# Second-half rank blocks of a sparse key table, read by VectorE from PSUM instead of from an fp16 copy in SBUF

## The chip, the cores and the metric

One core of one Trainium2 chip runs the whole program. The metric is the device time of one execution in microseconds, as the median of several runs. Five engines run their own instruction streams and meet at semaphores: TensorE (PE), VectorE (DVE), ScalarE (ACT), GpSimd (POOL, which here issues only indirect gathers) and SyncE (SP, which issues plain transfers).

## The reference

A small audio tower of nine layers runs over 16 independent inputs ("pictures") of 250 x 64; after the first layer each has T = 242 tokens of 64 channels. The layer that the change touches is a memory with product keys, the step after the third attention:

```python
q = (x @ Wq_pk).reshape(b, n, P, HEADS, DIM_KEY).transpose(2, 0, 1, 3, 4)
sim = jnp.einsum('pbnhd,pkhd->pbnhk', q, pk_keys)
scores, idx = jax.lax.top_k(sim, PK_TOPK)
idx0 = idx[0]
idx1 = idx[1] * NUM_KEYS
...
final_scores, pk_idx = jax.lax.top_k(score, FINAL_TOPK)
...
k = jnp.einsum('bnhk,bnhkd->bnhd', kv_scores, keys_table[ind])
v = jnp.einsum('bnhk,bnhkd->bnhd', kv_scores, values_table[ind])
```

For each token and each of 8 heads the best 16 of 64 x 64 key pairs are chosen, and the weighted rows of two tables of 4096 rows per head are summed.

## The kernel before

The kernel works through the 16 pictures in a pipeline of turns. Turn k runs the front of picture k (`front_tensor`, `front_vector`, `front_scalar`: token window, attention, experts, key choice), the table sums and head attention of pictures before it, and the back layers of picture k - 3. Each engine's program is written out by hand in order; there is no scheduler. A `Count` object hands out semaphore values and spreads row sums over the turn.

The 8 heads of the memory go two ways. Six (`GATHERED`) are fetched: POOL gathers 128 rows with each of 182 indirect transfers a picture (L1135, indices in `idxT`, written by DVE at L746), and PE sums them (L1162, in `sum_rows`), with ScalarE taking the sums away (`keep_sums`). Two (`DENSE`) read the whole table: for each of 32 tiles PE spreads scores and ranks, DVE masks (L1202), and PE multiplies by the table (L1467). A key pair belongs to a token if the number of its candidate is among the chosen; that is encoded as a rank for each of the 64 first keys (the first half) and each of the 64 second keys (the second half).

Making these ranks is the work around the change. At the end of a turn (`turned_tensor`) PE spreads the picked keys by three matmuls (L1575): into bank 4 the 16 x 8 first keys, into bank 6 the second keys, into bank 1 the number of places that count. Each result is 128 partitions by 484 columns (two heads by 242 tokens) in fp32. ScalarE copies all three as fp16 into `picked` (L982); PE waits for that, sums what rows are due, and starts the next turn with the matmuls of the token window (L1008, L1013, banks 0 to 2). DVE starts the next turn with `hot_vector`: for each of 8 groups of 8 keys it makes two blocks of 128 x 484 in fp16, one of the first half (L1236: where the picked first key is this partition's code, the number) and one of the second half (L1233: where the picked second key is the code, the constant rank). The code and the constant rank are scalars per partition, read from `const_sb`. The 16 blocks go through four places of `hot`, so the fifth waits until PE has used the first. PE (`placed_tensor`, L1439) adds the 16 blocks into bank 4 by a matmul each, after the window matmuls. ScalarE takes bank 4 away as `ranks` (L988), and PE goes on with the window scores (L1023), for which DVE waits at L541, then with row sums (L1156, L1162) and, after a layer norm on DVE, with L1033.

Bank 6 is next written by the back layers, which stand after the placing in PE's order.

Of the kernel before, what the change touches and what calls it, by code (L numbers as in the profile page):

```python
# [8 lines left out]
T = T_IN - WIN + 1  # L9
# [9 lines left out]
DENSE = 2  # L19
# [111 lines left out]
def tower(nc, x, xT, w64, w128, extra, lattice, pk_q, pk_k, rows, const, half, table, blocks, out):  # L131
    fp32, u32, fp16 = mybir.dt.float32, mybir.dt.uint32, mybir.dt.float16
    ALU, ACT, AX = mybir.AluOpType, mybir.ActivationFunctionType, mybir.AxisListType
# [10 lines left out]
    with ctx:  # L144
# [46 lines left out]
        picked = pr_all[:].rearrange("p i t -> p (i t)").bitcast(fp16).rearrange("p (n t) -> p n t", n=4)  # L191
        hot = prT_all[:].rearrange("p i t -> p (i t)").bitcast(fp16).rearrange("p (n t) -> p n t", n=4)
# [28 lines left out]
        ps = [psum[:, i] for i in range(8)]  # L221
# [13 lines left out]
        def K(name, parts=P):  # L235
            a, b = pconst[name]
            return const_sb[0:parts, a:b]
# [298 lines left out]
        def front_vector(dve, seen, b):  # L536
            h = h4[b % 4]
            hot_vector(dve, seen)
            dve.wait_ge(s_tok_score, seen(s_tok_score))
            score = ps[3][0:P, 0:2 * WIN].rearrange("p (t s) -> p t s", t=2)  # L540
# [363 lines left out]
        def front_scalar(act, seen, b):  # L904
# [73 lines left out]
            nc.scalar.activation(mixT, ps[1][0:n_cand + 2 * PK, 0:DENSE * T], ACT.Copy)  # L978
            nc.scalar.activation(score_hi[:], ps[0][:, 0:DENSE * T], ACT.Copy).then_inc(s_score_hi, 1)
            act.wait_ge(s_spread, seen(s_spread))  # L980
            for n, bank in enumerate((4, 6, 1)):
                last = nc.scalar.activation(picked[:, n], ps[bank][:, 0:DENSE * T], ACT.Copy)  # L982
            last.then_inc(s_picked, 1)

# [236 lines left out]
        def hot_vector(dve, seen):  # L1221


            if not seen.dense:
                return
            dve.wait_ge(s_picked, seen(s_picked))
            for n in range(16):
                block, second = divmod(n, 2)
                code = K("code", 128)[:, block:block + 1]
                if seen(s_placed, 1) > 4:  # L1230
                    dve.wait_ge(s_placed, seen(s_placed, 0) - 4)
                if second:
                    nc.vector.tensor_scalar(hot[:, n % 4], picked[:, 1], code, K("rank", 128), ALU.is_equal, ALU.mult)\  # L1233
                        .then_inc(s_hot, 1)
                else:
                    nc.vector.scalar_tensor_tensor(hot[:, n % 4], picked[:, 0], code, picked[:, 2], ALU.is_equal, ALU.mult)\  # L1236
                        .then_inc(s_hot, 1)

        def outs_vector(dve, seen, b):
# [463 lines left out]
        with nc.Block() as block:  # L1703
# [15 lines left out]
            @block.vector  # L1719
            def _(dve):  # L1720
                seen = Count()
                setup_vector(dve)
                for k in TURNS:
                    seen.turn(k)
                    if 4 <= k < B:
                        dve.wait_ge(s_stored, 16 * (k - 3))
                    if k < B:
                        front_vector(dve, seen, k)
                    else:
                        hot_vector(dve, seen)  # L1730
                        for slot in range(SLOT_COUNT):
                            back_vector(dve, seen, slot)
                        mixed_vector(dve, seen, k - 1)
                    if seen.heads:
                        outs_vector(dve, seen, k - 2)

            @block.scalar
            def _(act):
                seen = Count()
                for k in TURNS:  # L1740
                    seen.turn(k)
                    if k < B:
                        front_scalar(act, seen, k)
                    else:
                        ranks_scalar(act, seen)
                        if k == B:
                            keep_sums(act, seen, seen.take(HELD))
                        for slot in range(SLOT_COUNT):
                            back_scalar(act, seen, slot)
                            if k == B + 1 and slot % 3 == 2:  # L1750
                                keep_sums(act, seen, seen.take(1))
                        heads_scalar(act, seen, k - 1)
                    keep_sums(act, seen, seen.rest())
# [123 lines left out]
```

## Time and profile before

| | us |
|---|---|
| median of 3 runs | 3962.47 (3959.79 to 3967.44) |
| the profiled execution | 3971.55 |
| its span | 3969.7 |
| PE busy | 2933.9 (74%) |
| DVE busy | 2640.8 (67%) |
| POOL busy | 2796.7 (70%) |
| ACT busy | 1363.6 (34%) |
| mean granted TensorE clock | 0.727 |

The span is from the first instruction to the last in the profiled execution; 1.85 us of its time lie around the span. Busy shares are averages over stages with different limits.

### The profile page before, as it was taken

To read this page: it belongs to the slowest core of one execution; us is meant where nothing else is said; L and a number is where in the kernel's file an instruction comes from. 1 tells how busy PE (TensorE), PEld (TensorE's weight loads), DVE (VectorE), ACT (ScalarE), POOL (GpSimd) and SP (SyncE) were. 2 spreads that over 40 slices of the span, in tenths; PEclk is the share of its full clock that TensorE was granted. 3 is DMA by queue.
4 is the path that set the end of the run, shared out by engine and by line. 5 is a ranking of instruction groups with operands and counts; after the bars stand their busy time and mean duration, and the time that the engine had idled before them with its cause. 6 is when DMAs were issued, how large, how long until landed. Compare 5 with 4: busy or idle time off the path is not lost.

```text
span 3969.7 us, 54188 instructions
## 1 busy us (share of the span) xinstructions
PE 2933.9 (74%) x16742; PEld 1744.8 (44%) x16742; DVE 2640.8 (67%) x12757; ACT 1363.6 (34%) x3555; POOL 2796.7 (70%) x2916
## 2 busy tenths in 40 slices
PE   5367678787878878787787878788787878877744
PEld 3134345354544535454453545445354544535433
DVE  4667757686776768677676867767686776768322
ACT  2122233332423434242433324243332423333422
POOL 0177677777777777777777777777777777777771
PEclk6557678696867869687786958678696867869765
DMA  3022222132222213222221322222132222213220
GB/s 83 10 59 80 69 70 85 54 95 60 86 69 69 85 53 94 60 86 69 69 86 53 95 60 86 69 69 85 54 95 60 86 68 69 78 53 95 81 58 10
DMA packets 123561, 279.33 MB, mean 70 GB/s; under 512 B 53676, under 2 KB 55724, under 8 KB 122886
## 3 DMA queue, kind: packets, MB, share of 16 engines
q0 software_dynamic: 93184, 191.03, 17.5%
q1 hardware_dynamic: 30086, 84.84, 6.7%
q8 instruction: 132, 2.16, 0.2%
q14 instruction: 159, 1.30, 0.1%
HBM read 274.68 MB, written 0.99 MB: 69 GB/s over the span
## 4 chain that ended last, share of the span: by engine, by line
PE 44%; DVE 38%; ACT 9%; POOL 4%; issue 4%; DMA 1%; SPq 0%; POOLq 0%; DVEq 0%
PE psum L1162 5%; POOL rowbuf L1135 4%; PE psum L1467 4%; DVE lw L604 3%; DVE kvn L610 3%; DVE qT L1202 3%; PE psum L1096 3%; DVE cr L846 2%; DVE lw L798 2%; DVE kT L1202 2%; DVE i L794 2%; PE psum L456 2%; PE psum L1054 2%; DVE bv L841 2%; PE psum L431 2%
## 5 line engine op out<-in xcount | busy, mean ns | idle before, releaser
L1135 POOL DMA_INDIRECT rowbuf<-table,idxT x2912 | 2796.5, 960 | 1088.6 <-issue 881.7
L1457 PE MATMUL psum<-ranks,half_sb 128*128 128x484 f16 x512 | 202.7, 396 | 260.9 <-DVE qT L1202 126.0
L1202 DVE SCALAR_TENSOR_TENSOR qT<-psum,actT 128x484 f32<-128x484 f32 x256 | 167.6, 655 | 213.1 <-ACT actT L994 212.9
L1467 PE MATMUL psum<-qT,ring 128*128 128x242 f32 x1024 | 283.5, 404 | 0.0
L1467 PE MATMUL psum<-kT,ring 128*128 128x242 f32 x1024 | 263.7, 381 | 0.0
L1054 PE MATMUL psum<-latt,yT 64*121 64x512 f32 x512 | 217.1, 883 | 46.3 <-DVE lw L604 45.1
L1457 PEld LDWEIGHTS psum<-ranks,half_sb 128*128 128x128 f16 x512 | 50.5, 99 | 445.9 <-DVE qT L1202 254.6
L994 ACT ACTIVATE sm<-psum 128x484 f32<-128x484 f32 x256 | 147.5, 576 | 250.0 <-PE psum L1453 250.0
L1467 PEld LDWEIGHTS psum<-qT,ring 128*128 128x128 f32 x1024 | 222.4, 217 | 20.3 <-issue 2.3
L1452 PE MATMUL psum<-score_hi,half_sb 128*128 128x484 f16 x512 | 202.8, 396 | 32.3 <-ACT actT L994 30.0
L1162 PE MATMUL psum<-rowbuf,wmain 128*32 128x128 f32 x4608 | 211.9, 342 | 18.3 <-DMA rowbuf<-table,idxT 18.3
L1467 PEld LDWEIGHTS psum<-kT,ring 128*128 128x128 f32 x1024 | 199.7, 196 | 29.9 <-issue 4.9
L994 ACT ACTIVATE actT<-psum 128x484 f32<-128x484 f32 x256 | 147.0, 574 | 184.2 <-PE psum L1453 184.1
L1453 PE MATMUL psum<-score_lo,half_sb 128*128 128x484 f16 x512 | 200.7, 392 | 0.0
L406 ACT ACTIVATE std<-mv,eps 121x2 f32<-121x2 f32 x112 | 33.0, 294 | 455.1 <-DVE mv L390 454.5
L1162 PEld LDWEIGHTS psum<-rowbuf,wmain 128*32 128x32 f32 x4608 | 154.9, 137 | 50.7 <-DMA rowbuf<-table,idxT 19.0
L1202 DVE SCALAR_TENSOR_TENSOR kT<-psum,sm 128x484 f32<-128x484 f32 x256 | 166.6, 651 | 14.4 <-ACT sm L994 13.3
L417 PE MATMUL psum<-const_sb,y 121*64 121x121 f32 x192 | 57.6, 401 | 149.1 <-DVE y L400 148.9
L604 DVE TENSOR_TENSOR lw<-psum,sc 121x512 f32<-121x512 f32 x256 | 160.1, 684 | 3.1 <-PE psum L1054 0.2
L1054 PEld LDWEIGHTS psum<-latt,yT 64*121 64x121 f32 x512 | 92.2, 253 | 157.4 <-DVE lw L604 125.2
L610 DVE TENSOR_REDUCE kvn<-lw 121x32 f32<-121x2048 f32 x64 | 146.3, 2286 | 2.2
L1236 DVE SCALAR_TENSOR_TENSOR prT<-pr,const_sb 128x484 f16<-128x484 f16 x128 | 91.9, 718 | 67.7 <-PE psum L1439 64.0
(365 smaller groups left out, 6354.0 us busy)
## 6 DMA issues: line engine op xcount, KB each, us to landing
ring<-blocks SPq DMA_DIRECT2D x128, 512.0 KB
rowbuf<-table,idxT POOLq DMA_INDIRECT x2912
xwin<-x SPq DMA_DIRECT2D x32, 272.2 KB
xT_sb<-xT SPq DMA_DIRECT2D x32, 62.5 KB
const_sb<-const SPq DMA_DIRECT2D x1, 1227.0 KB
half_sb<-half SPq DMA_DIRECT2D x1, 1182.0 KB, 25.7
rowbuf<-lattice SPq DMA_DIRECT2D x1, 1024.0 KB, 23.4
out<-h SPq DMA_DIRECT2D x16, 60.5 KB
```

The lines of the kernel that those rows point to most:

```text
L604: nc.vector.tensor_tensor(lw[:, n % 4].rearrange("p (d e) -> p d e", d=8), ps[(0, 1, 2, 4)[n % 4]][0:P, :].rearrange("p (d e) -> p d e", d=8),
L610: nc.vector.tensor_reduce(kvn[:, t, 32 * (c // 4):32 * (c // 4) + 32], lw[:].rearrange("p b (d e) -> p (b d) e", d=8), AX.X, ALU.add).then ...
L994: nc.scalar.activation(expd[j % 2], ps[4][:, 0:DENSE * T], ACT.Exp, scale=1.0 / SCALE).then_inc(s_d_exp, 1)
L1054: nc.tensor.matmul(ps[(0, 1, 2, 4)[n % 4]][0:P, :], yT2[own, tile(t)], latt[own, 512 * (c // 2):512 * (c // 2) + 512], start=True, stop=Tr ...
L1096: nc.tensor.matmul(ps[1 + t][0:P, :], actT[:, c, tile(t)], V("l1_wd")[:, 512 * c:512 * c + 512], start=c == 0, stop=False)
L1135: pool.indirect_dma_start(rowbuf[:, n % SLOTS, i], None, table, bass.IndirectOffsetOnAxis(ap=idxT[b % 2][:, at:at + 1], axis=0))\
L1162: last = nc.tensor.matmul(ps[7][32 * g:32 * g + 32, 0:128], weights_of(b, u * GROUP + i), rowbuf[:, (b * UNITS + u) % SLOTS, i], start=a == 0,
L1202: nc.vector.scalar_tensor_tensor(masked[j % 2], ps[5][:, 0:DENSE * T], 64.0, expd[j % 2], ALU.is_gt, ALU.mult)\
L1452: nc.tensor.matmul(ps[4][:, 0:DENSE * T], half_of("sel", 128 * j), score_hi[:], start=True, stop=False)
L1453: nc.tensor.matmul(ps[4][:, 0:DENSE * T], half_of("sel", 128 * j), score_lo[:], start=False, stop=True)\
L1457: nc.tensor.matmul(ps[5][:, 0:DENSE * T], half_of("sel", 128 * j), ranks[:], start=True, stop=True)\
L1467: last = nc.tensor.matmul(ps[6][:, h * T:h * T + T], ring[:, load % RING, n % LOAD, h], masked[j % 2][:, h * T:h * T + T], start=j == 0 an ...
```

## The change

ScalarE copies banks 4 and 1 only, and `picked` holds them as numbers 0 and 1. The second-half block reads the picked second keys from bank 6 itself, in fp32. The first-half block is as before, with the new numbering. Nothing else changes, neither the order of the work nor a wait.

```diff
             act.wait_ge(s_spread, seen(s_spread))
-            for n, bank in enumerate((4, 6, 1)):
+            for n, bank in enumerate((4, 1)):
                 last = nc.scalar.activation(picked[:, n], ps[bank][:, 0:DENSE * T], ACT.Copy)
             last.then_inc(s_picked, 1)
...
                 if second:
-                    nc.vector.tensor_scalar(hot[:, n % 4], picked[:, 1], code, K("rank", 128), ALU.is_equal, ALU.mult)\
+                    nc.vector.tensor_scalar(hot[:, n % 4], ps[6][:, 0:DENSE * T], code, K("rank", 128), ALU.is_equal, ALU.mult)\
                         .then_inc(s_hot, 1)
                 else:
-                    nc.vector.scalar_tensor_tensor(hot[:, n % 4], picked[:, 0], code, picked[:, 2], ALU.is_equal, ALU.mult)\
+                    nc.vector.scalar_tensor_tensor(hot[:, n % 4], picked[:, 0], code, picked[:, 1], ALU.is_equal, ALU.mult)\
                         .then_inc(s_hot, 1)
```

## Rows read from the trace of the kernel before

**Rows 1.** The chain that ended last: shares of the span by engine.

```profile
PE 44%; DVE 38%; ACT 9%; POOL 4%; issue 4%; DMA 1%; SPq 0%; POOLq 0%; DVEq 0%
```

**Rows 2.** The chain at one seam: start us, us on the chain, engine, tensor, line.

```profile
2036.92 0.63 PE psum L1575 x3
...
2037.58 1.51 ACT pr L982 x3
...
2046.36 0.32 DVE prT L1233
2046.68 0.63 DVE prT L1236
...
2051.17 0.70 PE psum L1439 x2
2051.87 2.28 PE psum L1023 x20
...
2054.40 1.05 PE psum L1162 x32
```

**Rows 3.** The same chain near the end of the span.

```profile
3656.91 0.96 POOL rowbuf L1135
...
3884.57 2.52 DMA rowbuf<-table,idxT
```

**Rows 4.** Timeline (start, us), the chain, and groups (busy us, mean ns).

```profile
2039.29 0.72 DVE L1236 SCALAR_TENSOR_TENSOR prT<-pr,const_sb 128x484 f16<-128x484 f16 x1 [0.18 <-DVE h L1242]
...
2045.64 0.72 DVE L1236 SCALAR_TENSOR_TENSOR prT<-pr,const_sb 128x484 f16<-128x484 f16 x1 [4.36 <-PE psum L1439]
...
2067.91 0.38 DVE L1273 TENSOR_SCALAR cs<-psum 64x242 f32<-64x242 f32 x1
2068.22 0.39 DVE L1274 TENSOR_SCALAR cr<-psum 64x242 f32<-64x242 f32 x1
...
2085.24 2.50 DVE lw L604 x4
...
L604 DVE TENSOR_TENSOR lw<-psum,sc 121x512 f32<-121x512 f32 x256 | 160.1, 684 | 3.1 <-PE psum L1054 0.2
...
L1233 DVE TENSOR_SCALAR prT<-pr,const_sb 128x484 f16<-128x484 f16 x128 | 51.3, 401 | 0.0
...
L982 ACT ACTIVATE pr<-psum 128x484 f16<-128x484 f32 x48 | 24.1, 575 | 19.7 <-PE psum L1575 19.7
```

**Rows 5.** Stretches of the seam: us, busy PE PEld DVE ACT POOL, granted clock, DMA.

```profile
2038.30:2048.50 10.20, 9.32 (x37) 3.50 (x37) 5.66 (x16) 2.45 (x5) 7.71 (x9) 0.50 0.19 52
2048.50:2055.30 6.80, 6.04 (x61) 4.04 (x60) 3.66 (x12) 0.79 (x2) 5.33 (x5) 1.00 0.17 45
2055.30:2062.60 7.30, 5.36 (x54) 3.24 (x49) 6.25 (x19) 3.71 (x13) 5.47 (x7) 0.50 0.33 80
```

**Rows 6.** The chain at the seam after 421 us.

```profile
436.50 3.25 PE psum L1023 x20
...
440.16 1.91 PE psum L1162 x32
```

**Rows 7.** POOL: waits (us, times, longest) and timeline in the block stretch.

```profile
POOL rowbuf L1135 <- DVE idxT L746: 25.9, 10, 10.9
...
2048.75 1.28 POOL L1135 DMA_INDIRECT rowbuf<-table,idxT  x1 [0.30 <-issue]
2050.34 1.59 POOL L1135 DMA_INDIRECT rowbuf<-table,idxT  x1 [0.30 <-issue]
2052.24 0.94 POOL L1135 DMA_INDIRECT rowbuf<-table,idxT  x1 [0.30 <-issue]
```

**Rows 8.** The chain where four later turns begin.

```profile
647.72 0.63 PE psum L1575 x3
...
2732.06 0.63 PE psum L1575 x3
...
2961.74 0.63 PE psum L1575 x3
...
3426.00 0.63 PE psum L1575 x3
```

## Prediction, made before the change was run

> **What bounds the kernel now.** First the chain of waits, as shares [rows 1]: PE and DVE together hold 82% of it, ScalarE 9%, POOL 4%. So no engine is simply full; a relay between PE and DVE sets the time, and a change counts where it stands in that relay. Next the same chain in order of time, at the seam between two turns [rows 2]. The reader is to see the hand-over: three spread matmuls (L1575), then ScalarE's three copies (L982, 1.51 us), then PE's window matmuls of the next picture (L1008, L1013), then PE's placing (L1439). From 2045.64 on [rows 4] DVE paces the placing: a first-half block (L1236), a second-half block (L1233), alternately, until PE's last two L1439 at 2051.17; then L1023 and the row sums L1162. Each block is written into one of four places of `hot`, so blocks 0 to 3 are made ahead, under the window matmuls, and blocks 4 to 15 (six pairs) run against PE one by one. The same pieces stand in the chain at all 15 seams from 213 to 3426 us. The sixteenth (3658 us) does not count: from 3656.91 on the chain goes through POOL's last gathers, until their last landing at 3884.57 [rows 3].
>
> **The change part by part.** *ScalarE* copies two banks instead of three. The three take 1.51 us [rows 2] and one takes 0.575 (mean of 48) [rows 4], so one step is (1.51 - 0.575) / 2 = 0.47 us. PE waits for the last copy before L1008, so the whole seam begins 0.47 us earlier. DVE gains nothing from that: its first block waits for DVE's own L1242 and starts at 2039.29, after the copies [rows 4].
>
> *DVE's second half* is the term that matters. L1233 now takes 0.401 us [rows 4], and in the chain it occupies 0.32 us before the next starts [rows 2]. No row of before shows a two-scalar operation on 484 columns of a bank, so I build its step from others. From a bank, 242 columns (L1273) are followed by the next after 2068.22 - 2067.91 = 0.31 us; of 512 columns (L604) four take 2.50 us, one of them 0.684, so the step is (2.50 - 0.684) / 3 = 0.605 [rows 4]. That is 1.09 ns a column; 484 columns cost 0.575. Scalars read from SBUF come on top: L1236 has one and steps at 0.634 on 484 columns, 0.059 more. L1233 has two (code and rank): 0.575 + 2 x 0.059 = 0.69 us. Bounds: below, 0.32, if the bank is read as fast as the copy; 0.575 if the scalars are free; above, 0.77, if no part overlaps with the next (L1233 now hides 0.08 of its 0.40). I take 0.69, since its two parts come from operations that read a bank and read scalars.
>
> One pair then takes 0.63 + 0.69 = 1.32 us, against 0.63 + 0.32 = 0.95 now; 0.37 more, six times: +2.24 us a seam (0, 1.55 and 2.72 at the bounds). The four blocks made ahead cost two times 0.37 us more, and stay hidden: DVE idles 4.36 us after them, until PE frees the first place [rows 4]. If that cover were gone, each pair would cost its 0.37 too. Behind DVE's blocks waits L541, which needs L1023 anyway. Net: 2.24 - 0.47 = +1.77 us a seam, times 15: +26.5 us.
>
> The Trainium skill, "VectorE: DVE Perf Modes", section "Rules for kernel authors", speaks against this change: take the slow rate on a matmul's output, or copy it to SBUF first if many operations will read it; eight do here. Its cycle table would make the new operation (120 + 484) / 0.96 = 629 ns, an estimate; taken as the step, a seam costs 6 x 0.31 - 0.47 = 1.4 us and all of them 21 us. No row of before shows this very operation.
>
> *The clock behind it.* In this seam PE runs at half its clock (0.50, 1.2 GHz) while it does the window matmuls and the first blocks, gets the full one (1.00, 2.4 GHz) at 2048.5, and loses it at 2055.3, while the first batch of row sums is just ending (2054.40 + 1.05) [rows 2, 5]. What it pays at the lower level, the seam after 421 us shows: L1023 3.25 instead of 2.28 us, the first batch 1.91 instead of 1.05 [rows 2, 6]. Of the 15 first batches 13 took 1.05 to 1.08; those after 421 and 2732 us were already slow. Does the high stretch move with the work? Before the fall PE does the thin end of the blocks and the small matmuls of L1023, and after the change it has still less to do in a microsecond there; nothing in that asks for a longer stretch, so I leave its end at 2055.3. L1023, pushed to 2053.64, then gets 1.66 of its 2.28 us at full clock, and the other 27% cost 0.88 instead of 0.62 us (+0.26); the first batch falls out whole (+0.86). That is 1.12 us in 13 seams: +14.6 us.
>
> *Sum.* 26.5 + 14.6 = +41 us. The durations are of a profiled execution of 3971.55 us, 0.2% above the median of the runs, 3962.47: it would take 4012.6, and the runs' median 3962.47 + 41 = 4004 us (+1.0%).
>
> *POOL* issues gathers all the time; in the block stretch two of its gathers take 1.28 and 1.59 us instead of 0.94 [rows 7]. Fewer fast DVE operations may shorten these. That is hidden while POOL waits for DVE's indices, as it did 10 times (25.9 us) [rows 7]. In the last batch, where POOL is on the chain, it is worth 1 us at most.
>
> **The rivals.** *The clock goes with the work*: the high stretch ends later by as much as the work. For it: the clock answers to what PE does. Then only 26.5 us stay: 3989 us. The opposite edge is that the slower blocks keep the clock from rising: 0.97 + 0.86 in 13 seams, 24 us, with the 26.5: 4013; and with the upper step, 34 + 24: 4020.
>
> *The turn takes the delay back* (not slower). Turns do the same work and yet differ: from L1575 to L1575 nine of the twelve from 647.72 to 3426.00 take 231.9 to 232.3 us, such as the last two, (3426.00 - 2961.74) / 2 = 232.1; the one from 2732.06 to 2961.74 took 229.7 [rows 8]. So the place of the clock's rises behind the seam is worth 2 us and more, and a turn that arrives late can meet a rise earlier in its work. If that settles all turns at 232.1, only the lucky ones are lost: the twelve average (3426.00 - 647.72) / 12 = 231.5, so 0.6 x 15 = 9 us at most: 3962 to 3971. It decides only where the delay is no more than a turn can shift. The difference of 2.4 us at 2961.74 was not passed on, the next turns had the usual length; so a delay of 2.9 us (1.77 + 1.12) is probably past that point, one of 1.77 on the edge.
>
> *The bank is read as fast as the copy*: the step stays 0.32, only ScalarE's 0.47 x 15 = 7 us go: 3955. L604 and L1273 speak against it.
>
> *POOL sets the turn*, and gains from slower DVE operations. Price: 0.34 + 0.65 = 1.0 us a turn, 15 us: 3947. It decides if POOL's gathers end after the index is there; the 10 waits say the reverse for two turns in three. The Trainium skill, "SBUF — State Buffer", section "Who interferes with whom", has the rule: DVE in a mode with two ports shuts GpSimd out of SBUF for the whole instruction. The 1.28 and 1.59 us agree with that.
>
> **How the numbers follow.** Forecast (clock stretch stays, or does not rise; 3995 to 4020): 0.47. Clock goes with the work (3978 to 3995): 0.25. Taken back (3962 to 3971): 0.13. Bank as fast (3955): 0.07. POOL (3947): 0.03. Still slower, with turns that lose another rise: 0.05. Two runs of this kernel differ by about 0.2% (8 us), and less cannot be told from no change. Faster by more than that: POOL and half of "bank as fast", 0.07. Within: the other half and most of "taken back", 0.15. Slower: 0.78. The range for 8 in 10 leaves out the two low cases and part of the third, and the one above: 3966 to 4020.
>
> **What would show it.** Right: L1233 near 0.77 us from `psum`, step 0.69; pairs in the chain at 1.32; L982 32 times, two in 1.04 us; L1439's last pair 1.8 us later after L1575; L1023 near 2.5 us and the first L1162 batch at 1.9 in most turns; turns near 234.5 us. Wrong: L1233 at 0.5 us or less; or the seam longer as said and the turn still 232; or L1162's first batch still at 1.05 (then 3989); or POOL without waits for L746.

## Result and profile after

The changed kernel took 4014.73 us (median of 5 runs, 3993.40 to 4021.47), the kernel before 3962.47 us on the same chip: a ratio of 1.0124, 95% interval 1.0103 to 1.0145, so 49 us more by the ratio (41 to 57; the two medians lie 52 apart). The forecast was 4004, in a range from 3966 to 4020. The profiled execution of the changed kernel took 3993.40 us and is the fastest of the five, against 3971.55 for the profiled one of before; its span is 3991.6 us, 21.9 longer than before's 3969.7. So its rows show how the time is lost, and less than the whole of it.

The groups by line, of the profile after (busy us, mean ns; then idle time before them and what ended it):

```profile
L1233 DVE TENSOR_SCALAR prT<-psum,const_sb 128x484 f16<-128x484 f32 x128 | 99.0, 774 | 0.0
...
L982 ACT ACTIVATE pr<-psum 128x484 f16<-128x484 f32 x32 | 16.6, 571 | 20.4 <-PE psum L1575 20.4
```

L1233 now reads `psum` in 774 ns where it took 401 [rows 4], and ScalarE makes 32 copies, not 48. The chain's shares have changed places at the top: before, PE led with 44% [rows 1].

```profile
DVE 41%; PE 41%; ACT 9%; issue 4%; POOL 4%; DMA 1%; SPq 0%; DVEq 0%; POOLq 0%
```

One seam of the chain after (start us, us on the chain), to be held against [rows 2]:

```profile
2060.44 0.72 DVE prT L1236
2061.16 0.69 DVE prT L1233
2061.85 0.63 DVE prT L1236
2062.48 0.69 DVE prT L1233
...
2069.11 4.13 PE psum L1023 x20
2073.24 0.41 PE psum L1156
2073.65 1.91 PE psum L1162 x32
```

A pair is 0.63 + 0.69 = 1.32 us. But L1023's twenty take 4.13 us where they took 2.28 [rows 2], and more than the 3.25 of the seam after 421 us [rows 6]. That seam was no measure of the lower level: its L1023 began at 436.34, and its first microsecond still ran at 2.4 GHz (before; columns as in [rows 5]):

```profile
436.40:437.40 1.00, 1.00 (x11) 0.98 (x9) 0.00 (x0) 0.57 (x1) 0.70 (x2) 1.00 0.12 37
```

The seam of after in stretches shows why its twenty take longer still:

```profile
2053.10:2063.30 10.20, 9.16 (x36) 3.36 (x36) 6.41 (x14) 1.99 (x4) 8.07 (x8) 0.51 0.20 52
2063.30:2066.70 3.40, 2.13 (x6) 0.51 (x6) 3.40 (x6) 0.00 (x0) 2.49 (x3) 0.97 0.17 45
2066.70:2076.80 10.10, 8.89 (x62) 6.61 (x65) 4.83 (x11) 1.32 (x5) 7.66 (x9) 0.51 0.19 50
```

The granted clock rises to 2.4 GHz as before, about 11.7 us after the first L1575 (2063.3 - 2051.57; before 2048.5 - 2036.76; the edges of the stretches are good to 0.3 us). It falls back to 1.2 GHz after 3.4 us, not 6.8 [rows 5]. In the 3.4 us PE was busy 2.13 us, with six placing matmuls between waits for DVE; in the 6.8 us of before 6.04, the end of the placing and all of L1023 among it. So L1023 runs at the lower level from its first matmul.

The timeline of the same seam, after (start us, us):

```profile
2051.57 0.78 PE L1575 MATMUL psum<-qp,half_sb 82*128 82x484 f16 x3
2053.98 1.18 PE L1008 MATMUL psum<-xT_sb,w_sb 64*128 64x242 f32 x4 [1.64 <-DVE wtail L778]
...
2068.90 4.34 PE L1023 MATMUL psum<-w_sb,pks_all 128*121 128x2 f32 x20
...
2073.58 1.93 PE L1162 MATMUL psum<-rowbuf,wtail 128*32 128x128 f32 x32
...
2082.66 1.06 PE L1033 MATMUL psum<-yT,l_a 64*64 64x242 f32 x2 [0.46 <-ACT yT L411]
```

And of the seam before at 2036.76:

```profile
2039.18 1.18 PE L1008 MATMUL psum<-xT_sb,w_sb 64*128 64x242 f32 x4 [1.64 <-ACT pr L982]
...
2051.70 2.44 PE L1023 MATMUL psum<-w_sb,pks_all 128*121 128x2 f32 x20
...
2054.33 1.08 PE L1162 MATMUL psum<-rowbuf,wtail 128*32 128x128 f32 x32
...
2062.57 0.66 PE L1033 MATMUL psum<-yT,l_a 64*64 64x242 f32 x1 [0.46 <-ACT yT L411]
```

Counted from the first L1575 of a seam (so are all times with a plus sign below), L1008 starts at 2.41 now and at 2.42 before: ScalarE's spared copy has bought nothing, since DVE's weight blocks (L778), for which PE waits there too, now end last. L1023 starts at 17.33 (14.94), the first L1162 at 22.01 (17.57), the first L1033 (gT in the expectations below) at 31.09 (25.81). The seam is 5.28 us longer: 2.39 ahead of L1023, 2.05 on it, 0.84 behind it.

Eleven of the 15 seams grow by 5.2 to 5.9 us. The first two grow by 4.6 and 2.9, and two others, from 652.83 and 1117.02 us, by 2.4 only: there the clock is at its upper level through the seam's first 11 us, the window matmuls run at twice the speed, and the placing begins earlier. L1023 takes 4.34 us in all 15. One of the two, as a stretch and in the timeline:

```profile
652.83:664.00 11.17, 7.58 (x44) 2.75 (x41) 10.27 (x19) 2.60 (x5) 8.43 (x10) 1.00 0.20 54
```

```profile
667.29 4.34 PE L1023 MATMUL psum<-w_sb,pks_all 128*121 128x2 f32 x20
```

Together the 15 seams are 71 us longer than before's, in an execution that is 21.9 us longer.

The rest of the turn, from the first L1033 to the next L1575, before and then after (two successive turns of after, the later one on top):

```profile
2062.57:2268.73 206.16, 159.75 (x889) 96.74 (x890) 147.06 (x752) 75.80 (x196) 156.49 (x164) 0.75 0.26 76
```

```profile
2082.66:2283.86 201.20, 154.54 (x888) 93.30 (x889) 146.79 (x752) 75.69 (x196) 151.17 (x158) 0.78 0.27 75
1847.32:2051.57 204.25, 157.73 (x889) 94.56 (x890) 146.88 (x752) 75.64 (x196) 150.49 (x158) 0.76 0.27 74
```

The same work takes 201.20 us at a mean clock of 0.78, or 204.25 at 0.76, where before it took 206.16 at 0.75. So eight of the 14 turns after the first come to the old 232.1 to 232.3 us again (31.09 + 201.20 = 232.29). Four took 234.8 to 235.4 us, longer than any before: two with this seam, and the two with the short one; the 14 average 232.3 us, before 231.2. The first took 215.7 for 207.7.

What is not given back is seen on POOL, whose gathers fill the span. Their group before and after (busy us, mean ns; idle time and its endings):

```profile
L1135 POOL DMA_INDIRECT rowbuf<-table,idxT x2912 | 2796.5, 960 | 1088.6 <-issue 881.7 <-DVE idxT L742 178.6 <-DVE idxT L746 25.9
```

```profile
L1135 POOL DMA_INDIRECT rowbuf<-table,idxT x2912 | 2785.2, 956 | 1121.8 <-issue 879.2 <-DVE idxT L742 177.0 <-DVE idxT L746 61.9
```

Busy and idle time come to 3885.1 and 3907.0 us, and 84.6 us of each span lie outside. The 21.9 us between the spans are 36.0 more of waiting for the later index (L746), less 11.3 of gathers, and small change.

### The profile page after: what moved, and what is told of

Its sections match the earlier page's. It is cut to its first block, busy times and chain, and to the rows that moved or that the text cites. A ratio compares the mean times of both kernels' runs of the same rounds, so it can differ in the third digit from the quotient of the medians.

```text
span 3991.6 us, 54172 instructions
## 1 busy us (share of the span) xinstructions
PE 2936.7 (74%) x16742; PEld 1747.2 (44%) x16742; DVE 2684.4 (67%) x12757; ACT 1355.2 (34%) x3539; POOL 2785.4 (70%) x2916
## 4 chain that ended last, share of the span: by engine, by line
DVE 41%; PE 41%; ACT 9%; issue 4%; POOL 4%; DMA 1%; SPq 0%; DVEq 0%; POOLq 0%
PE psum L1162 6%; PE psum L1467 4%; POOL rowbuf L1135 4%; DVE lw L604 4%; DVE kvn L610 4%; DVE qT L1202 3%; DVE cr L846 2%; DVE lw L798 2%; DVE kT L1202 2%; PE psum L1096 2%; DVE i L794 2%; DVE prT L1233 2%; PE psum L456 2%; DVE prT L1236 2%; PE psum L1023 2%
## 5 line engine op out<-in xcount | busy, mean ns | idle before, releaser
L1054 PE MATMUL psum<-latt,yT 64*121 64x512 f32 x512 | 225.4, 888 | 47.2 <-DVE lw L604 46.1
L1162 PE MATMUL psum<-rowbuf,wmain 128*32 128x128 f32 x4608 | 210.9, 341 | 14.6 <-DMA rowbuf<-table,idxT 14.6
L1162 PEld LDWEIGHTS psum<-rowbuf,wmain 128*32 128x32 f32 x4608 | 154.1, 136 | 46.9 <-DMA rowbuf<-table,idxT 15.3
L1439 PE MATMUL psum<-prT,half_sb 128*128 128x484 f16 x256 | 118.4, 514 | 33.4 <-DVE prT L1233 14.4
```

Of the source, the lines that this page charges most:

```text
L1054: nc.tensor.matmul(ps[(0, 1, 2, 4)[n % 4]][0:P, :], yT2[own, tile(t)], latt[own, 512 * (c // 2):512 * (c // 2) + 512], start=True, stop=Tr ...
L1162: last = nc.tensor.matmul(ps[7][32 * g:32 * g + 32, 0:128], weights_of(b, u * GROUP + i), rowbuf[:, (b * UNITS + u) % SLOTS, i], start=a == 0,
L1439: nc.tensor.matmul(ps[4][:, 0:DENSE * T], half_of("place", 120 - 64 * second - 8 * block), hot[:, n % 4], start=n == 0, stop=n == 15).then ...
```

## Experiments

Ratios are to the kernel before on the same chip, whose median was 3965.18 us beside the first four runs, 3969.66 beside the next four and 3972.49 beside the last. 0.1% is 4 us. Each ratio stands with its 95% interval.

**Which part costs.** Three copies stay, and DVE reads the bank (line 1233 alone):

```
-    nc.vector.tensor_scalar(hot[:, n % 4], picked[:, 1], code, ...
+    nc.vector.tensor_scalar(hot[:, n % 4], ps[6][:, 0:DENSE * T], code, ...
```

> ScalarE copies all three banks as before, VectorE still reads the second keys from bank 6. Theory (VectorE's slower block is the whole change, and ScalarE's third copy was never last because PE also waits for VectorE's weight blocks L778): like the changed kernel, about 4015 us, within 8 us; L1575 to L1008 stays at 2.3 us. Rival (the prediction's term of 0.47 us a seam is real): 7 us slower than the changed kernel, L1575 to L1008 0.4 to 0.5 us longer than in it.

1.0095 (1.0076 to 1.0114). With the third copy the kernel is not slower than without it (1.0124), so that copy's removal was worth nothing that can be measured; the loss comes with the bank. Its profiled execution took 4009.79 us, 16 more than the changed kernel's. Seven of its 15 seams have L1023 at +17.3 and the first L1033 at +31.1, as the changed kernel's have, none is longer behind the first two, and its 14 turns after the first average 233.5 us, not 232.3: the longer time comes out of the turns, not out of the seam.

Only blocks 1 and 3, which are made ahead, read the bank:

```
+    keys = ps[6][:, 0:DENSE * T] if n < 4 else picked[:, 1]
...
```

> Only blocks 1 and 3 of the 16, which are made ahead of PE, read bank 6; the other six second-half blocks read the copy. Theory (only blocks against PE count): as before, 3962 us within 8 us, though VectorE is busy 0.75 us more a seam. Rival (reading the bank costs by itself, through contention or VectorE's total time): a quarter of the change's loss, 13 us slower.

1.0003 (0.9991 to 1.0016). In its groups 32 blocks take 774 ns, and the time does not move:

```profile
L1234 DVE TENSOR_SCALAR prT<-pr,const_sb 128x484 f16<-128x484 f16 x96 | 38.5, 401 | 0.0
...
L1234 DVE TENSOR_SCALAR prT<-psum,const_sb 128x484 f16<-128x484 f32 x32 | 24.8, 774 | 0.0
```

So two blocks a seam at the bank's price are free while PE does the window matmuls.

The same test with the last three of the six that PE waits for (`n > 10` in place of `n < 4`):

> The kernel before with three copies on ScalarE, and only the last three of the eight second blocks (n = 11, 13, 15) made straight from the bank: half of the six pairs that TensorE waits for. Theory (VectorE's extra 0.37 us per such block): placed later by 3 x 0.37 = 1.1 us per seam, so 15 x 1.1 = 17 us without the clock; with the clock's share and what later turns take back, 3970 to 3990. Rival (the loss is all of the clock's fall, which comes whole or not at all): either about 3966, no change, or about 4010, as with all eight.

1.0067 (1.0043 to 1.0092), 27 us (17 to 37). L1023 starts at +16.22 in 11 of 15 seams, 1.28 later, near 3 x 0.37 = 1.11. But the clock falls as with all eight blocks: L1023 takes 4.34 us in 14 of 15 seams, and the first batch 1.94 in all. One of them:

```profile
2064.51 4.34 PE L1023 MATMUL psum<-w_sb,pks_all 128*121 128x2 f32 x20
```

So the rival was right on the clock in the seam, which comes whole, and wrong on the time: the placing grows with the number of blocks, and so does the loss.

Is it the bank, or the four-byte numbers in it? ScalarE copies the keys as fp32 into SBUF:

```
+    for own, bank in ((picked[:, 0], 4), (keys32, 6), (picked[:, 1], 1)):
+        last = nc.scalar.activation(own, ps[bank][:, 0:DENSE * T], ACT.Copy)
```

> The second keys are copied to SBUF as before, but as fp32; all eight blocks read that copy. Tells what makes the block slow. Theory (one column at a time is read from a bank, while SBUF gives more whatever the width): L1233 between 0.40 and 0.55 us, step near 0.44, seam less than 1 us longer, 3962 to 3980 us. Rival (the fp32 width alone makes it slow): L1233 at 0.77 us and the changed kernel's time, about 4015.

1.0029 (1.0018 to 1.0041), 12 us, as the theory had it. Its group:

```profile
L1234 DVE TENSOR_SCALAR prT<-pr,const_sb 128x484 f16<-128x484 f32 x128 | 67.2, 525 | 0.0
```

401 ns from 16 bits in SBUF, 525 from 32 bits in SBUF, 774 from 32 bits in the bank: a third of the added duration is the width, two thirds the place.

**Lateness alone.** The kernel before, with five unused ScalarE copies ahead of `s_picked`:

```
+    for own in [picked[:, 3]] + [spare[:, n] for n in range(4)]:
+        last = nc.scalar.activation(own, ps[1][:, 0:DENSE * T], ACT.Copy)
```

> The kernel before with five more copies on ScalarE in front of s_picked: PE's window matmuls start 2.3 us later at each seam, with the placing itself unchanged. Theory (the thin placing cuts PE's fast stretch): L1023 stays near 2.3 to 2.6 us, the seam is about 2.3 to 3.5 us longer and the time is at or below 3962 + 15 x 2.3 = 3997 us. Rival (any delay of this size moves the turn by the same step): L1023 at 4.1 us, turns of 235 us and about 4015 us.

1.0043 (1.0028 to 1.0059), 17 us. L1008 starts at +4.70, 2.28 us later. Some window matmuls then run at the full clock, so that L1023 comes only 1.1 us later in seven seams (+16.0 to +16.1), 1.4 to 2.3 in the others, and takes 2.44 us in 13 of 15. In most the first L1033 comes at +27.7, 1.9 later. So this run does not delay L1023 by as much as the change does (2.39 us). What it shows is that a later start of the window matmuls leaves L1023 at the upper level. In the profiled executions the 15 seams together are 32 us longer than before's here, 55 with the last three blocks and 71 with the change; the runs lose 17, 27 and 49. So between a half and 70% of what the seams grow by is lost in all three, a rough figure, since it sets one execution's seams against the runs. The change costs more because its seam grows more, by the pairs and by L1023 and the sums at the lower level.

**The clock.** The changed kernel, with a matmul into bank 5, where nothing reads it, behind each placing matmul from the eighth on:

```
+    if n >= 7:
+        nc.tensor.matmul(ps[5][:, 0:DENSE * T], half_of("sel", 0), half_of("sel", 0, DENSE * T), start=True, stop=True)
```

> The changed kernel with one more matmul behind each placing matmul from the eighth on, into bank 5, which nothing reads at that time: VectorE's work stays as in the changed kernel, TensorE has more to do while it waits for VectorE. Theory (most of the seam's added time is TensorE's clock falling one step earlier, because TensorE has less to do while VectorE prepares a pair): the placing pair stays at 1.32 us, the granted clock stays up longer, L1023's twenty take less than 4.13 us (2.3 to 3.0), the seam from the first L1575 to gT shrinks from 31.1 towards 28, and the time falls from 4014 to 3975 to 3995. Rival (the placing itself is all of the cost, the clock follows a grid that work does not move): L1023 stays at 4.1 us and the time is 4010 to 4025, or above, since the extra matmuls queue ahead of real ones.

1.0038 (1.0025 to 1.0052): 34 of the 49 us are gone (24 to 44), with DVE's work as it was. One seam of it, timeline and then stretch:

```profile
2063.94 2.44 PE L1023 MATMUL psum<-w_sb,pks_all 128*121 128x2 f32 x20
...
2066.57 1.08 PE L1162 MATMUL psum<-rowbuf,wtail 128*32 128x128 f32 x32
```

```profile
2058.50:2068.00 9.50, 8.57 (x71) 4.35 (x69) 6.12 (x14) 1.00 (x4) 7.26 (x8) 1.00 0.16 48
```

With PE busy 8.57 of 9.50 us the granted clock stays at its upper level, L1023 and the first batch are back at 2.44 and 1.08 us, and the first L1033 comes at +28.3 in seven seams. In five others the clock falls during L1023, which takes 3.2 us, and the first L1033 comes at +30.0.

Its control, the same matmuls in the kernel before:

> The kernel before with the same extra matmuls into bank 5 behind the placing matmuls from the eighth on: a control for the changed kernel with them. Theory (they repay only a clock that had fallen; in the kernel before L1023 already runs at the high level in 13 of 15 seams, 14.94 to 17.57 us): nothing to win, ratio to before within 0.998 to 1.003. Rival (the extra matmuls are worth their 30 us anywhere, whatever VectorE does): 3930 to 3950, a ratio below 0.996.

0.9962 (0.9949 to 0.9975). My expectation failed: they win 15 us here too, and hardly in the seam, where the first L1033 comes at +26.2 to +26.3 in seven of 15, against +25.8. Whole turns are shorter: nine of 14 take 230.0 us or less, before three (one from 1336.77 us takes 227.35 at a mean clock of 0.77). POOL hardly waits, and the chain that ended last, of which POOL held 4% before [rows 1], now lies on its gathers:

```profile
POOL rowbuf L1135 <- DVE idxT L746: 10.9, 1, 10.9
```

```profile
POOL 66%; issue 22%; DVE 6%; PE 4%; ACT 1%; DMA 1%; SPq 0%; POOLq 0%; DVEq 0%
```

So the 34 us are not all shown to be a repayment: the extra matmuls also win where L1023 ran at the upper level already, and POOL may have kept the control from winning more. Taken as they stand, the two kernels with PE kept busy differ by 1.0038 / 0.9962 = 1.0076, 30 us (23 to 38), 15 seams of 2.0 us, near the 2.24 of the pairs. That would leave 19 us of the 49 (8 to 30) to the clock. This split is an estimate and not shown, since POOL holds up one of the two kernels and not the other. What is shown is L1023 back at the upper level in ten of 15 seams, and 34 us with it.

**More places.** `hot` gets eight places for four, four of them in a tensor that is free then; first with the change, then without it:

```
+    more = outT[:].rearrange("p i t -> p (i t)").bitcast(fp16).rearrange("p (n t) -> p n t", n=4)
+    hot_at = lambda n: hot[:, n % 4] if n % 8 < 4 else more[:, n % 4]
...
-    if seen(s_placed, 1) > 4:
-        dve.wait_ge(s_placed, seen(s_placed, 0) - 4)
+    if seen(s_placed, 1) > 8:
+        dve.wait_ge(s_placed, seen(s_placed, 0) - 8)
```

> The changed kernel with eight places for the rank blocks where it had four, so that VectorE runs up to eight blocks ahead of TensorE's placing. Theory (only the blocks that VectorE makes while TensorE waits for them cost anything): TensorE waits for four pairs, not six, so the last placing matmul comes 2 x 1.32 = 2.6 us earlier than in the changed kernel, which is 0.4 us earlier than in the kernel before (4 x 1.32 = 5.3 against 6 x 0.95 = 5.7); the time comes back to within 0.4% of the kernel before, 3945 to 3980, with VectorE's step still at 0.69 us. Rival (what costs is VectorE's busy time in the turn, or the bank being read while TensorE writes others): 4000 to 4020, as before this edit.

> The kernel before with eight places for the rank blocks. Theory: TensorE waits for four pairs of 0.95 us and not six, so placing ends up to 1.9 us earlier; with later turns taking back part of it, as they took back part of the delays, a gain of 0 to 25 us: 3935 to 3966. Rival (the turn is set by something else, such as the index and its gathers on POOL, so an earlier seam only waits elsewhere): within 0.2% of 3962 to 3966, or above.

With the change 1.0002 (0.9990 to 1.0013), without it 0.9963 (0.9948 to 0.9977). The chain of the first:

```profile
2276.61 0.63 DVE outT L1238
2277.23 0.69 DVE outT L1235
2277.93 0.63 DVE outT L1238
2278.56 0.70 DVE outT L1235
2279.26 0.05 issue
2279.31 0.38 PE psum L1441
2279.68 2.28 PE psum L1025 x20
```

The pair is still 1.32 us. In this seam and four others L1025 (L1023 before) starts at +14.5 to +14.7, up to 2.8 earlier than in the changed kernel (two pairs: 2.64), and runs at the full clock. In eight others the window matmuls had met the full clock; there L1025 starts at +13.5, takes 4.34 us, and the next L1035 (L1033 before) comes at +27.3. One of them:

```profile
1123.66 4.34 PE L1025 MATMUL psum<-w_sb,pks_all 128*121 128x2 f32 x20
```

So more places took away the pairs' delay, and the lower level of the clock in part of the seams only. The change costs 1.0002 / 0.9963 = 1.0039 here, 15 us (8 to 23), where four pairs come to 4 x 0.37 x 15 = 22. And eight places without the change beat both kernels. There the chain lies on POOL, which waits for one index besides the first; so the 15 us, too, are against a kernel that POOL holds up:

```profile
POOL 52%; issue 18%; DVE 13%; PE 13%; ACT 3%; DMA 1%; SPq 0%; POOLq 0%; DVEq 0%
```

```profile
POOL rowbuf L1137 <- issue: 885.2, 2905, 0.3
POOL rowbuf L1137 <- DVE idxT L744: 180.1, 1, 180.1
POOL rowbuf L1137 <- DVE idxT L748: 11.5, 1, 11.5
```

POOL's own need, (2789.6 of gathers + 885.2 of issue) / 16 = 229.7 us a turn, 16 times, the two waits and the 84.5 us outside are 3951 of the 3952.5 us of its span. From here on an earlier seam should buy nothing, as the next bears out:

> The kernel before with eight places for the rank blocks and the extra matmuls into bank 5 as well. Theory (with eight places six of the fifteen seams of the profiled execution ran L1023 or the first L1162 batch at the low level, first batch 1.94 us and not 1.08): the extra matmuls hold the high level there, gT at 23.5 to 24 in every seam, and the time is 3940 to 3955. Rival (an earlier seam waits later in the turn for POOL's gathers): as with eight places alone, 3950 to 3956, or above, since the matmuls queue ahead of real ones.

0.9960 (0.9947 to 0.9973), as without the extra matmuls. These do hold the upper level: L1025 takes 2.44 us in all 15 seams, where without them it does in seven and takes 3.35 to 3.64 in eight (the expectation counts six). But the first L1035 comes anywhere from +21.7 to +26.6, not at the 23.5 to 24 that the expectation names, and no time is won. POOL waits once besides the first index here too (11.3 us): where it sets the turn, the clock in the seam is worth nothing.

**What is late next.** The wait for L778 goes from ahead of L1008 to ahead of L1023; in the changed kernel, and in the one with eight places:

```
-    pe.wait_ge(s_wblk, b)
+    pe.wait_ge(s_score_lo, b)
...
     placed_tensor(pe, seen)
+    if b:
+        pe.wait_ge(s_wblk, b)
```

> The changed kernel with TensorE's wait for VectorE's weight blocks (L778) moved from ahead of the front matmuls L1008 to ahead of L1023; the front waits for L761 instead. Theory (the copy taken off ScalarE gave nothing because L778 ended just as late): now L1008 starts about 1.9 us after the first L1575 and not 2.42, the placing 0.3 to 0.5 us earlier, and the time falls by 15 x 0.3 to 0.5 = 5 to 7 us at most, to 4005 to 4012. Rival (another wait is next, or the turn gives it back): L1008 still at 2.4, or earlier and the time unchanged at 4010 to 4018.

> The kernel before with eight places and the wait for L778 moved behind the placing. ScalarE's third copy stays, and ends within 0.2 us of L778. Theory: the front starts at most 0.2 us earlier, the time is that of eight places alone, 3948 to 3955. Rival (the front's order against VectorE's weight blocks matters for more than its start): below 3945.

In the changed kernel 1.0069 (1.0054 to 1.0084): 22 us less than without the move (12 to 32), three times the 7 us that 0.5 us in 15 seams come to. L1008 starts at +1.91, so L778 was what hid ScalarE's gain. In seven seams of 15 the front is then early enough to run at the full clock (four in 0.68 us, where they took 1.18), and the line that was L1033 comes at +27.7 to +27.8, in six others at +30.6:

```profile
1591.12 0.68 PE L1008 MATMUL psum<-xT_sb,w_sb 64*128 64x242 f32 x4 [1.13 <-ACT pr L982]
1591.73 0.64 PE L1013 MATMUL psum<-xT_sb,w_sb 64*64 64x242 f32 x8
```

That turn took 231.5 us, the next, without the early clock, 235.5. The changed kernel has two such seams without the move. The 15 seams together are 22 us shorter than in its trace. That this is where the 22 us of the runs come from is argued and not shown: the profiled execution with the move took 4004.48 us, more than the changed kernel's 3993.40. With eight places and three copies 0.9947 (0.9934 to 0.9960): beside 0.9963 no difference that can be told.

## Why the prediction came out as it did

**DVE's second half: right.** 774 ns, a step of 0.69 and a pair of 1.32 us are what was said. Six pairs at 2.24 us a seam are 34 us; the runs with PE kept busy give 30 (23 to 38), one of them held up by POOL. That the two pairs made ahead are hidden was right (1.0003). The step came out as the sum that counts the two scalars; that the scalars are what lifts it from 0.575 to 0.69 is not shown, since no run takes one away. The Trainium skill, "VectorE: DVE Perf Modes", gives 629 ns by the cycle table of its errata section (estimate); the trace has 774 and a step of 0.69 us, and the measurement decides. Its section "Rules for kernel authors" (copy a matmul's output to SBUF first if many operations read it) the runs bear out.

**ScalarE's copy: wrong, -7 us that did not come.** The step "PE waits for the last copy before L1008, so the whole seam begins 0.47 us earlier" did not ask what is late next. DVE's L778 was: L1008 starts 0.01 us earlier, not 0.47. The wait in the trace of before named only the last of the two.

**The clock: right in kind, its term mis-sized.** The step "I leave its end at 2055.3" failed. In the seam shown, as in most, the high stretch began where it did and ended 3.4 us sooner. L1023 then costs 2.05 more, not 0.26; the stretch behind it costs 0.84, as said (0.86). That seam grew by 5.28 us, not by 2.9. The rival's edge of 4013 us was near the time, but it priced L1023 at the lower level by the 3.25 us of the seam after 421 us, whose first microsecond ran at the upper one: 0.97 more, where it costs about twice that.

**Nothing given back: wrong.** In the profiled execution the 15 seams are 71 us longer and the span 21.9; the runs lose 49. The forecast gave the rival of a turn that takes the delay back 0.13, and only for a delay of no more than a turn can shift. In fact both hold side by side: the rest of most turns ran 2 to 5 us shorter at a higher mean clock, and some turns came out at 234.8 to 235.4 us all the same. "Turns near 234.5 us" fits these four of 14 and not the other ten. So it is in part luck that 4004 is near 4014.73: a seam taken too short and a turn taken too stiff offset each other.

**The rivals.** "The bank is read as fast" is out (774 ns). "The clock goes with the work" is out for the end of the stretch. "POOL" did not set the time of the changed kernel: its gathers took 11.3 us less in all, and its waits 36.0 more. It does set that of the versions at 3951 to 3957 us.

**Open.** How the 49 us divide between the pairs and the clock, why one execution has more turns of 235 us than another, and by what way extra matmuls in the seam raise the mean clock behind it in the kernel before, no run here settles.

## What to carry to other kernels

Where two engines hand work to each other, price an operand by its place on the waiting side, and look for depth first: four more places took back most of what the bank cost (49 to 15 us, the 15 against a kernel that POOL's gathers hold up), and alone made the kernel 0.4% faster than before. A longer wait of PE is paid twice if it comes where the granted clock hangs on PE's work; read the stretches' clock and busy time on both sides of the wait. Before counting a gain, ask what is late next, at the wait (L778) and for the turn (POOL's 229.7 us of 232.1).

## What the runs showed of the hardware

- The same operation of 484 columns with two scalars from SBUF: 401 ns from 16-bit numbers in SBUF, 525 from 32-bit ones, 774 from the bank.
- In the changed kernel the granted clock fell after a stretch in which PE was busy 2.13 of 3.4 us, between waits for DVE; with extra matmuls that nobody reads PE was busy 8.57 of 9.50 us, and the clock stayed up.
- Extra matmuls that nobody reads made the kernel before 15 us faster and the changed one 34 us. The mean granted clock of their executions was 0.738 against 0.731, and 0.740 against 0.728 (medians).
- An edit that starts a stage 0.5 us earlier was worth 22 us (12 to 32) in the runs. In its trace the stage met the full clock in seven of 15 seams, without the edit in two; that this is the cause is argued.
